# An attention layer on one core: one reduction and one activation over two PSUM banks for two heads, in place of one for each

## Chip, cores and metric

The program runs on one core of a Trainium2 chip. The metric is the device time of one execution in microseconds (us). Of the kernel before, three runs are shown, and one further execution was taken with a profile.

## What is computed

Two transformer layers over 32 batch entries of 384 tokens with 192 features. The change is in the second layer's attention: 12 heads of 16 features, on an input that is quantised to 8 bits, with a softmax that replaces the exponential by a power of two whose fraction is linear:

```
scale = max(|x|) / 127;  xq = clip(round(x / scale), -128, 127) * scale
Q, K, V = xq @ Wq + bq, xq @ Wk + bk, xq @ Wv + bv      # 12 heads of 16
z = (Q @ K.T) * log2(e);  z = z - max(z, over the keys)
p = 2**floor(z) * (1 + z - floor(z));  attn = p / sum(p)
h = h + (attn @ V) @ Wo + bo
h = h + gelu(layernorm(h) @ in_weight.T + in_bias) @ out_weight
```

## The kernel before

The kernel is written engine by engine, with semaphores by hand. Its last block computes the second layer. The work is one `step` for each batch entry b, and each engine has its own `step` (TensorE at line 1983, ScalarE 2142, VectorE 2293, GpSimd 1828, SyncE 1718), with the same nest: `for s in range(9)`, `for k in range(4)`. Three token tiles of 128 by 12 heads make 36 score products of 128 x 384; product n = 4s + k belongs to token tile s mod 3 and head `4 * (s // 3) + k`. A step is a software pipeline over five batch entries: for b the exponentials and the weighing of the values, for b + 1 the scores whose maxima are wanted, for b + 2 queries, keys and their splitting, for b + 3 the quantising, for b - 1 the output projection, the normalisation and the first feed-forward product, for b - 2 the last one. Such other work hangs on fixed values of s and k, nearly all of them with k = 1 or k = 3, so behind the second and the fourth product of an s.

Each product is made twice. `scores` (line 1899, the matmul at 1911) forms S for the batch entry b + 1, with queries as rows, in the banks 0 and 1 of PSUM in turn, and VectorE's `maxima` (line 2226, the reduction at 2230) takes the negative maximum over the keys from it. GpSimd's `maxima_parts` (line 1791) splits these maxima into three fp16 parts, TensorE turns them (`maxima_rows`, 1918), ScalarE copies them out (`copy_rows`, 2140), SyncE stores and loads them as further rows of the stacked operand. `shifted_scores` (line 1921, the matmul at 1933) then forms T for batch entry b, transposed and with the maximum subtracted by the product itself, in the banks 2 and 3 in turn. ScalarE's `weights` (line 2116, the activation at 2122) scales it, adds a constant, cuts at zero and writes it as an int32, whose bits are the power of two as fp32. `weigh_values` (line 1936, matmuls at 1947) multiplies four heads' tiles with the values, for the s before.

TensorE's order within one (s, k) is T, then S, then the other work. S of a product takes the other head of the same pair (`other(k)`), so that T and S that follow one another use different halves of TensorE's rows. The ping-pong over two banks rests on two lines, at 1910 and 1932:

```
if n >= 2 or not first:
    pe.wait_ge(max_ready.sem, max_ready.nth(b, n - 1))
...
if n >= 2 or not first:
    pe.wait_ge(p_ready.sem, p_ready.nth(b, n - 1))
```

So product n waits for the reader of product n - 2, the last one in the same bank. A step runs to the order of each engine's queue; nothing reorders it but the hardware's prefetch of weights. Ahead of the first step, all 36 S of batch entry 0 are made in a loop of their own, where VectorE's loop (from line 2368) puts one piece of the quantising of batch entry 2 behind each of the first four s.

Of the kernel before, what the change touches and what calls it, by code (L numbers as in the profile page):

```python
# [19 lines left out]
NT = 3  # L20
# [90 lines left out]
def tower(nc, x, w_a, w_b, we_a, we_b, w_down_e, wq_a, wq_b, w_down0, w_out1, w_o, consts, params, out):  # L111
# [16 lines left out]
    with ctx:  # L128
# [1502 lines left out]
        s_psum = sig("s_psum", NH * NT)  # L1631
        max_ready = sig("max_ready", NH * NT)
        nm_step = sig("nm_step", 10)
# [5 lines left out]
        sT_psum = sig("sT_psum", NH * NT)  # L1639
        p_ready = sig("p_ready", NH * NT)  # L1640
        pv_done = sig("pv_done", NS)
# [30 lines left out]
        with nc.Block() as block:  # L1672
# [97 lines left out]
            def _(pool):  # L1770
# [20 lines left out]
                def maxima_parts(b, c):  # L1791
                    g = slice(0, GA) if c == 0 else slice(GA, NG)
                    k = 5 * c
                    pool.wait_ge(max_ready.sem, max_ready.nth(b, 24 if c == 0 else 36))
                    if c == 1:
# [76 lines left out]
            def _(pe):  # L1872
# [26 lines left out]
                def scores(b, par_, s, k, first=False):  # L1899

                    n = 4 * s + k
                    st_ = stacks[par_]
                    h = head_at(s, other(k))
                    r = slice((h % 2) * HALF, (h % 2) * HALF + 3 * DH)
                    if n == 0:
                        pe.wait_ge(x_stack.sem, x_stack.nth(b))
                    if n == 24:
                        pe.wait_ge(y_stack.sem, y_stack.nth(b))
                    if n >= 2 or not first:
                        pe.wait_ge(max_ready.sem, max_ready.nth(b, n - 1))  # L1910
                    nc.tensor.matmul(S[n % 2], st_[r, h // 2, cols(s % NT)], st_[r, NG + h // 2, :],  # L1911
                                     start=True, stop=True).then_inc(s_psum.sem, 1)
# [8 lines left out]
                def shifted_scores(b, par_, s, k, first):  # L1921
# [7 lines left out]
                    if n == 24:  # L1929
                        pe.wait_ge(b_maxima.sem, b_maxima.nth(b))  # L1930
                    if n >= 2 or not first:
                        pe.wait_ge(p_ready.sem, p_ready.nth(b, n - 1))
                    nc.tensor.matmul(T[n % 2], st_[r, NG + h // 2, cols(s % NT)], st_[r, h // 2, :],  # L1933
                                     start=True, stop=True).then_inc(sT_psum.sem, 1)

                def weigh_values(b, par_, s, first):

                    j, m = s // NT, s % NT
                    if s == 0:
                        pe.wait_ge(v1_ready.sem, v1_ready.nth(b))  # L1940
                    pe.wait_ge(p_ready.sem, p_ready.nth(b, 4 * s + 4))
                    if m == 0 and (j >= 2 or not first):
# [160 lines left out]
            def _(act):  # L2103
# [12 lines left out]
                def weights(b, s, k, first):  # L2116

                    n = 4 * s + k
                    act.wait_ge(sT_psum.sem, sT_psum.nth(b, n + 1))
                    if k == 0 and (s >= 3 or not first):  # L2120
                        act.wait_ge(pv_done.sem, pv_done.nth(b, s - 2))
                    nc.scalar.activation(pT[n % 12], T[n % 2], ACT.Relu, scale=LOG2E * BITS,  # L2122
                                         bias=cst[:, K_QSC:K_QSC + 1]).then_inc(p_ready.sem, 1)
# [18 lines left out]
                def step(b, par_, first, attn, nxt, n2, f, e):  # L2142
                    q0, q1 = par_, 1 - par_
                    for s in range(NS):
                        for k in range(4):
                            if attn:
                                weights(b, s, k, first)
# [46 lines left out]
            def _(dve):  # L2194
# [31 lines left out]
                def maxima(b, s, k):  # L2226
                    n = 4 * s + k
                    h = head_at(s, other(k))
                    dve.wait_ge(s_psum.sem, s_psum.nth(b, n + 1))
                    nc.vector.tensor_reduce(negmax[:, s % NT, h % 2, h // 2:h // 2 + 1], S[n % 2], AX.X, ALU.max,  # L2230
                                            negate=True).then_inc(max_ready.sem, 1)
# [61 lines left out]
                def step(b, par_, first, attn, nxt, n3, f, e):  # L2293
                    q0, q1 = par_, 1 - par_
                    for s in range(NS):
                        for k in range(4):
                            if nxt:
                                maxima(b + 1, s, k)
# [69 lines left out]
                for s in range(NS):  # L2368
                    for k in range(4):
                        maxima(0, s, k)  # L2370
# [102 lines left out]
```

## Time and profile before

| | us |
|---|---|
| median of three runs | 2820.2 (2818.34 to 2820.68) |
| profiled execution, its own time | 2818.38 |
| its span | 2816.6 |
| TensorE busy | 2417.3 (86%) |
| VectorE busy | 1995.3 (71%) |
| ScalarE busy | 1378.2 (49%) |
| GpSimd busy | 1374.3 (49%) |

Of the page's parts, the busy table above tells how full an engine is on average over stages with different limits. The second layer's attention runs from about 1620 us to the end, some 1200 us. What limits it is read from stretches of that part alone, from the timeline of one step of some 36 us, and from what ended the idle time of each engine.

### The profile page before, as it was taken

The page shows a single profiled execution, that of the slowest core. Times are in us where ns is not written, and L with a number is a line of the kernel's source. Part 1 is how long each engine was busy: PE and PEld are TensorE (multiplying, and loading weights), DVE is VectorE, ACT ScalarE, POOL GpSimd, SP SyncE. Part 2 cuts the span into 40 slices and gives each one's busy share as a digit, 9 for nine tenths or more (in the row PEclk, how much of TensorE's full clock was granted, in tenths as well). Part 3 has the DMA queues.
Part 4 walks back from the last instruction along what each step waited for, and adds up shares of the span by engine and source line. Part 5 has one row for each costly group of instructions (what it writes and reads, how often), then busy time and mean ns, then how long its engine had stood idle before and what let it go on. Part 6 is the DMA issues. An engine that isn't in the chain of part 4 may idle for free. (4 is left out here: it accounts for less than half of the span.)

```text
span 2816.6 us, 61887 instructions
## 1 busy us (share of the span) xinstructions
PE 2417.3 (86%) x16840; PEld 1548.0 (55%) x16841; DVE 1995.3 (71%) x5613; ACT 1378.2 (49%) x2800; POOL 1374.3 (49%) x2193
## 2 busy tenths in 40 slices
PE   4699999999999967999900179999999999999998
PEld 3578887878888745777600024444444444444444
DVE  4678888888888732333358478888888888888883
ACT  2333333333433312444323147676666667676664
POOL 1466767777676744666657423333333333333321
PEclk9899999999999988999955579999999999999999
DMA  4354343443334324555468222222222222222210
GB/s 141 96 135 105 96 102 103 100 105 101 105 96 102 92 72 128 136 129 137 120 213 279 90 74 75 76 76 74 73 76 76 74 77 73 77 77 77 76 50 18
DMA packets 389597, 280.49 MB, mean 100 GB/s; under 512 B 205248, under 2 KB 350688, under 8 KB 389408
## 3 DMA queue, kind: packets, MB, share of 16 engines
q1 hardware_dynamic: 363424, 238.63, 32.0%
q0 software_dynamic: 26112, 41.13, 4.5%
q8 instruction: 28, 0.46, 0.1%
q14 instruction: 33, 0.27, 0.0%
HBM read 105.46 MB, written 133.27 MB: 85 GB/s over the span
## 5 line engine op out<-in xcount | busy, mean ns | idle before, releaser
L2122 ACT ACTIVATE big<-ps,cst 128x384 int32<-128x384 f32 x1152 | 602.6, 577 | 220.5 <-PE ps L1933 218.1
L2230 DVE TENSOR_REDUCE negmax<-ps 128x1 f32<-128x384 f32 x1152 | 580.7, 545 | 139.8 <-PE ps L1911 135.4
L348 PE MATMUL ps<-ffx,wa_hi 128*128 128x384 f16 x1152 | 379.1, 330 | 7.5 <-DVE h L1165 5.2
L1947 PE MATMUL ps<-big 128*32 128x384 f32 x2304 | 246.8, 500 | 0.5 <-ACT big L2122 0.4
L938 ACT ACTIVATE silu<-ps 128x384 f32<-128x384 f32 x192 | 94.1, 490 | 264.1 <-PE ps L348 263.8
L810 PE MATMUL ps<-wdown,gu 128*128 128x192 f32 x1152 | 203.7, 328 | 1.8 <-DVE pos_odd L1136 1.1
L1454 DVE TENSOR_TENSOR gu<-ps,stacks 128x512 f32<-128x512 f32 x56 | 58.8, 1049 | 198.7 <-PE ps L1331 198.7
L348 PEld LDWEIGHTS ps<-ffx,wa_hi 128*128 128x128 f16 x1152 | 112.7, 98 | 147.6 <-issue 82.5
L810 PEld LDWEIGHTS ps<-wdown,gu 128*128 128x128 f32 x1152 | 189.8, 191 | 2.4 <-issue 1.2
L348 PE MATMUL ps<-ffx,wb_hi 128*128 128x384 f16 x576 | 188.8, 328 | 0.0
L348 PE MATMUL ps<-ffx,wb_lo 128*128 128x384 f16 x576 | 188.8, 328 | 0.0
L348 PE MATMUL ps<-ffx,wa_lo 128*128 128x384 f16 x576 | 188.8, 328 | 0.0
L1911 PE MATMUL ps<-stacks 48*128 48x384 f16 x576 | 166.6, 343 | 20.7 <-DMA stacks<-parts_scratch 13.3
L1933 PE MATMUL ps<-stacks 64*128 64x384 f16 x576 | 159.3, 331 | 16.8 <-ACT big L2122 11.6
L1798 POOL TENSOR_SCALAR nmf<-negmax 128x24 f32<-128x24 f32 x64 | 17.0, 266 | 320.2 <-DVE negmax L2230 320.2
L1877 PE MATMUL ps<-id,qnat 128*128 128x128 f16 x192 | 17.2, 229 | 181.4 <-DVE qnat L2214 180.8
L1933 PE MATMUL ps<-gu 64*128 64x384 f16 x576 | 157.4, 331 | 14.0 <-ACT big L2122 13.3
L1911 PE MATMUL ps<-gu 48*128 48x384 f16 x576 | 160.5, 332 | 0.3 <-DVE negmax L2230 0.2
L1343 PE MATMUL ps<-wdown_e,gu 128*128 x896 | 156.4, 328 | 2.4 <-issue 2.4
L1343 PEld LDWEIGHTS ps<-wdown_e,gu 128*128 128x128 f32 x896 | 150.2, 192 | 10.6 <-issue 2.7
L1310 POOL DMA_INDIRECT routed_y_scratch<-hid,owner_even x112 | 108.1, 965 | 63.3 <-issue 27.5
L1824 POOL CAST cx<-qd 128x192 f16<-128x192 f32 x96 | 32.9, 343 | 216.3 <-DVE qd L2245 216.3
(356 smaller groups left out, 6277.2 us busy)
## 6 DMA issues: line engine op xcount, KB each, us to landing
big<-routed_y_scratch SPq DMA_DIRECT2D x32, 576.0 KB, 5.0
h_scratch<-h SPq DMA_DIRECT2D x48, 288.0 KB, 4.7
x16a_scratch<-xh SPq DMA_DIRECT2D x32, 288.0 KB, 2.3
h2r<-h_scratch SPq DMA_DIRECT2D x32, 288.0 KB, 4.8
base_scratch<-h SPq DMA_DIRECT2D x32, 288.0 KB
big<-base_scratch SPq DMA_DIRECT2D x32, 288.0 KB, 3.0
h_even<-h_scratch SPq DMA_DIRECT2D x32, 288.0 KB, 2.7
parts_scratch<-decay SPq DMA_DIRECT2D x96, 96.0 KB, 1.8
```

Of the source, the lines that this page charges most:

```text
L348: last = nc.tensor.matmul(out_, w, a, start=i == 0, stop=i == len(terms) - 1)
L810: last = nc.tensor.matmul(D3[:, t, 0:D], gu[:, j, cols(t)], wdown0[:, j, :], start=j == 0, stop=j == HS0 - 1)
L938: nc.scalar.activation(silu[:, i % 2, :], G[i % 2][:, 0:N], ACT.Silu).then_inc(silu_ready.sem, 1)
L1310: nc.gpsimd.indirect_dma_start(yt_dram[:, :], to, y_tile[p][:, c, :], None).then_inc(y_sent[p].sem, 16)
L1343: last = nc.tensor.matmul(Y4[:, t, 0:D], h_tile[p][j][:, cols(t)], wdown_e[:, bass.ds(e + j, 1), :], start=j == 0, stop=j == 1)
L1454: nc.vector.tensor_tensor(fourth(h_tile[p][0]), by_token(UT[p]), by_token(s_tile[p][0]), ALU.mult).then_inc(hid1_ready.sem, 1)
L1824: nc.gpsimd.tensor_copy(cx16[:, :, 0:DH], c32).then_inc(cx_split.sem, 1)
L1911: nc.tensor.matmul(S[n % 2], st_[r, h // 2, cols(s % NT)], st_[r, NG + h // 2, :], start=True, stop=True).then_inc(s_psum.sem, 1)
L1933: nc.tensor.matmul(T[n % 2], st_[r, NG + h // 2, cols(s % NT)], st_[r, h // 2, :], start=True, stop=True).then_inc(sT_psum.sem, 1)
L1947: last = nc.tensor.matmul(ct[k * 32:k * 32 + 32], v1[par_][m][:, at:at + 2 * DH], pT[(4 * s + k) % 12].bitcast(F32), start=m == 0, stop=m ...
L2122: nc.scalar.activation(pT[n % 12], T[n % 2], ACT.Relu, scale=LOG2E * BITS, bias=cst[:, K_QSC:K_QSC + 1]).then_inc(p_ready.sem, 1)
L2230: nc.vector.tensor_reduce(negmax[:, s % NT, h % 2, h // 2:h // 2 + 1], S[n % 2], AX.X, ALU.max, negate=True).then_inc(max_ready.sem, 1)
```

## The change

The readers of the scores work on pairs of heads. VectorE's `maxima` is called for odd k alone, waits for both products and reduces both banks by one instruction of 128 x 2 x 384 into two values of each partition. ScalarE's `weights` is called for odd k alone and makes both tiles by one activation over the banks 2 and 3. Both semaphores count 18 a batch entry in place of 36. TensorE waits only ahead of the even n, and there for the reader of the whole pair before. S of even n goes to bank 1 and S of odd n to bank 0, so that the lower bank holds the even head.

```
-        max_ready = sig("max_ready", NH * NT)
+        max_ready = sig("max_ready", NH * NT // 2)
-        p_ready = sig("p_ready", NH * NT)
+        p_ready = sig("p_ready", NH * NT // 2)
...
-                    if n >= 2 or not first:
-                        pe.wait_ge(max_ready.sem, max_ready.nth(b, n - 1))
-                    nc.tensor.matmul(S[n % 2], st_[r, h // 2, cols(s % NT)], st_[r, NG + h // 2, :],
+                    if n % 2 == 0 and (n >= 2 or not first):
+                        pe.wait_ge(max_ready.sem, max_ready.nth(b, n // 2))
+                    nc.tensor.matmul(S[1 - n % 2], st_[r, h // 2, cols(s % NT)], st_[r, NG + h // 2, :],
...
-                    if n >= 2 or not first:
-                        pe.wait_ge(p_ready.sem, p_ready.nth(b, n - 1))
+                    if n % 2 == 0 and (n >= 2 or not first):
+                        pe.wait_ge(p_ready.sem, p_ready.nth(b, n // 2))
...
-                    pe.wait_ge(p_ready.sem, p_ready.nth(b, 4 * s + 4))
+                    pe.wait_ge(p_ready.sem, p_ready.nth(b, 2 * s + 2))
...
-                    n = 4 * s + k
-                    act.wait_ge(sT_psum.sem, sT_psum.nth(b, n + 1))
-                    if k == 0 and (s >= 3 or not first):
+                    n = 4 * s + k - 1
+                    act.wait_ge(sT_psum.sem, sT_psum.nth(b, n + 2))
+                    if k == 1 and (s >= 3 or not first):
                         act.wait_ge(pv_done.sem, pv_done.nth(b, s - 2))
-                    nc.scalar.activation(pT[n % 12], T[n % 2], ACT.Relu, scale=LOG2E * BITS,
+                    pair = big[:, n % 12 * N:(n % 12 + 2) * N].bitcast(I32).rearrange("p (t n) -> p t n", t=2)
+                    nc.scalar.activation(pair, ps[:, 2:4, 0:N], ACT.Relu, scale=LOG2E * BITS,
...
-                            if attn:
+                            if attn and k % 2:
                                 weights(b, s, k, first)
...
-                    h = head_at(s, other(k))
+                    g = head_at(s, k) // 2
                     dve.wait_ge(s_psum.sem, s_psum.nth(b, n + 1))
-                    nc.vector.tensor_reduce(negmax[:, s % NT, h % 2, h // 2:h // 2 + 1], S[n % 2], AX.X, ALU.max,
+                    nc.vector.tensor_reduce(negmax[:, s % NT, :, g], ps[:, 0:2, 0:N], AX.X, ALU.max,
...
-                            if nxt:
+                            if nxt and k % 2:
                                 maxima(b + 1, s, k)
...
-                    for k in range(4):
+                    for k in (1, 3):
                         maxima(0, s, k)
```

TensorE's queue at the first pair of s = 4 in a step of an even batch entry (L1979: the last feed-forward product at s = 3; L1933: T; L1911: S; L1947: the values' weighing). Before:

```order
L1979 MATMUL ps<-wout,att 128x192 x3
L1932 REGISTER_ALU
L1933 MATMUL ps<-stacks 128x384 [waits p_ready]
L1910 REGISTER_ALU
L1911 MATMUL ps<-gu 128x384 [waits max_ready]
L1932 REGISTER_ALU
L1933 MATMUL ps<-stacks 128x384 [waits p_ready]
L1910 REGISTER_ALU
L1911 MATMUL ps<-gu 128x384 [waits max_ready]
L1947 MATMUL ps<-big 32x384 [waits ct_free,p_ready]
```

The same place with the change:

```order
L1979 MATMUL ps<-wout,att 128x192 x3
L1932 REGISTER_ALU
L1933 MATMUL ps<-stacks 128x384 [waits p_ready]
L1910 REGISTER_ALU
L1911 MATMUL ps<-gu 128x384 [waits max_ready]
L1933 MATMUL ps<-stacks 128x384
L1911 MATMUL ps<-gu 128x384
L1947 MATMUL ps<-big 32x384 [waits ct_free,p_ready]
```

The four matmuls stand in the same order; the waits of the second T and of the second S are gone, and with them two register instructions.

VectorE's queue from the statistics of the normalisation (s = 3, k = 1) to the transposition of the weighed values (s = 3, k = 3). Before:

```order
L2265 BN_STATS st<-xs 128x6 [waits h4_ready]
L2265 BN_STATS st<-xs 128x6 x2
L2270 BN_AGGR mv<-st 128x2 [waits ln4_stat]
L2270 BN_AGGR mv<-st 128x2 x2
L2229 REGISTER_ALU
L2230 TENSOR_REDUCE negmax<-ps 128x1 [waits s_psum]
L2229 REGISTER_ALU
L2230 TENSOR_REDUCE negmax<-ps 128x1 [waits s_psum]
L2238 REGISTER_ALU [waits cx_ready]
L2239 STREAM_TRANSPOSE qd<-ps 128x384 [waits pv_done]
```

With the change, where the lines are numbered one higher:

```order
L2266 BN_STATS st<-xs 128x6 [waits h4_ready]
L2266 BN_STATS st<-xs 128x6 x2
L2271 BN_AGGR mv<-st 128x2 [waits ln4_stat]
L2271 BN_AGGR mv<-st 128x2 x2
L2230 REGISTER_ALU
L2231 TENSOR_REDUCE negmax<-ps 128x2 [waits s_psum]
L2239 REGISTER_ALU [waits cx_ready]
L2240 STREAM_TRANSPOSE qd<-ps 128x384 [waits pv_done]
```

One reduction with two values a partition stands at the place of the second of the two; nothing else has moved.

## Rows read from the trace of the kernel before

**Rows 1.** Stretches, one steady step: length, busy us of PE, PEld, DVE, ACT, POOL.

```profile
2231.20:2267.11 35.91, 34.72 (x265) 17.09 (x265) 30.01 (x75) 25.21 (x51) 11.74 (x27) 1.00 0.27 74
```

**Rows 2.** The page's costliest groups: busy us, mean ns of one, idle before and releaser.

```profile
L2122 ACT ACTIVATE big<-ps,cst 128x384 int32<-128x384 f32 x1152 | 602.6, 577 | 220.5 <-PE ps L1933 218.1
L2230 DVE TENSOR_REDUCE negmax<-ps 128x1 f32<-128x384 f32 x1152 | 580.7, 545 | 139.8 <-PE ps L1911 135.4
```

**Rows 3.** Timeline (start us, us, engine, line, operation), s = 7, then 8 to 0.

```profile
2248.13 0.49 PE L1911 MATMUL ps<-gu 48*128 48x384 f16 x2
...
2248.53 1.02 DVE L2230 TENSOR_REDUCE negmax<-ps 128x1 f32<-128x384 f32 x2 [0.78 <-PE ps L1911]
...
2251.86 0.49 PE L1911 MATMUL ps<-gu 48*128 48x384 f16 x2
...
2252.27 1.02 DVE L2230 TENSOR_REDUCE negmax<-ps 128x1 f32<-128x384 f32 x2
...
2252.45 1.04 ACT L2122 ACTIVATE big<-ps,cst 128x384 int32<-128x384 f32 x2
...
2253.54 0.33 PE L1933 MATMUL ps<-gu 64*128 64x384 f16 x1
...
2253.89 0.85 PE L1947 MATMUL ps<-big 128*32 128x384 f32 x8
```

**Rows 4.** Timeline, s = 3 to 4.

```profile
2232.46 0.99 DVE L2230 TENSOR_REDUCE negmax<-ps 128x1 f32<-128x384 f32 x2
...
2233.50 0.33 PE L1911 MATMUL ps<-gu 48*128 48x384 f16 x1
...
2233.76 0.85 PE L1947 MATMUL ps<-big 128*32 128x384 f32 x8
```

**Rows 5.** Timeline, s = 5 to 6, and within s = 6.

```profile
2240.62 2.12 ACT L2122 ACTIVATE big<-ps,cst 128x384 int32<-128x384 f32 x4
...
2242.06 0.85 PE L1947 MATMUL ps<-big 128*32 128x384 f32 x8
...
2243.47 1.01 DVE L2230 TENSOR_REDUCE negmax<-ps 128x1 f32<-128x384 f32 x2
...
2244.54 0.33 PE L1911 MATMUL ps<-gu 48*128 48x384 f16 x1
...
2244.81 0.34 PE L348 MATMUL ps<-ffx,wa_hi 128*128 128x384 f16 x1
```

**Rows 6.** Groups of instructions by shape: one operation at two widths.

```profile
L2106 ACT ACTIVATE qT<-ps 128x768 f16<-128x768 f16 x32 | 25.9, 810 | 31.4 <-PE ps L1877 31.4
...
L2127 ACT ACTIVATE ffx<-ps 128x384 f16<-128x384 f32 x32 | 15.7, 490 | 21.3 <-PE ps L1963 21.3
...
L1020 DVE TENSOR_REDUCE rowmax<-ps 64x3 f32<-64x192 f32 x64 | 22.7, 355 | 12.0 <-PE ps L714 9.3
```

**Rows 7.** Timeline, s = 2.

```profile
2262.13 1.02 DVE L2230 TENSOR_REDUCE negmax<-ps 128x1 f32<-128x384 f32 x2
...
2263.07 0.57 DVE L2252 STREAM_TRANSPOSE probT<-cx 128x384 f16<-128x384 f16 x1
...
2263.70 0.26 PE L1956 MATMUL ps<-xh_even,xsT_a 128*128 128x192 f16 x1
```

**Rows 8.** Timeline of the first batch's scores, ahead of the first step.

```profile
1622.85 0.50 PE L1911 MATMUL ps<-stacks 48*128 48x384 f16 x2 [13.26 <-DMA stacks<-parts_scratch]
1623.39 2.17 DVE L2230 TENSOR_REDUCE negmax<-ps 128x1 f32<-128x384 f32 x4 [29.36 <-PE ps L1911]
...
1634.23 4.46 DVE L2230 TENSOR_REDUCE negmax<-ps 128x1 f32<-128x384 f32 x8
...
1641.80 0.96 PE L1911 MATMUL ps<-stacks 48*128 48x384 f16 x2 [0.18 <-DVE negmax L2230]
...
1642.95 0.96 PE L1911 MATMUL ps<-stacks 48*128 48x384 f16 x2 [0.19 <-DVE negmax L2230]
...
1644.99 0.49 PE L1918 MATMUL ps<-id,nm_a 128*24 128x128 f16 x3
```

More of the change, by code:

```diff
@@ L1793, in maxima_parts @@
                     k = 5 * c
-                    pool.wait_ge(max_ready.sem, max_ready.nth(b, 24 if c == 0 else 36))
+                    pool.wait_ge(max_ready.sem, max_ready.nth(b, 12 if c == 0 else 18))
                     if c == 1:
```

## The prediction, made before the changed kernel was run

> **What bounds the kernel now.** Start with the stretches of the attention stage: in the steady part one batch takes 35.91 us, and in one such step TensorE is busy 34.72 us, VectorE 30.01, ScalarE 25.21 [rows 1]. TensorE's busy time counts matmuls that overlap, so it does not prove that TensorE has no gaps; but neither VectorE (84%) nor ScalarE (70%) is full. A cheaper instruction there pays only where TensorE waits for it. Then look at the two instructions that the change merges: 1152 activations at 577 ns and 1152 reductions at 545 ns, two for each of 18 pairs of heads in a step [rows 2]. Last, the timeline of one step, at every pair: which of three things decides when TensorE goes on behind the four matmuls of a pair, namely its own other work, ScalarE's two activations, or VectorE's two reductions. I call the pair by s and the k of its second head, T the transposed scores that ScalarE reads, S the scores that VectorE reads, and "next work" what TensorE runs behind the pair.
>
> The reader is to see in [rows 3] a pair that is bound by ScalarE: two activations from 2252.45 to 2253.49, T of the next pair's second head at 2253.54 (0.05 us later), the next work at 2253.89 (0.35 behind T). In [rows 4, 5] are pairs bound by VectorE: reductions end at 2244.48, S follows at 2244.54 (0.06), the next work at 2244.81 (0.27). A pair that waits for nothing issues its second head 0.16 us behind its first (two S matmuls in 0.49, one lasts 0.33 [rows 3]) and so takes 0.16 + 0.27 = 0.43 us. A reader that has waited starts 0.07 us behind its matmul's end (2248.13 + 0.33, then 2248.53 [rows 3]).
>
> **The change, part by part.** *One instruction instead of two.* A reduction of 192 columns in PSUM takes 355 ns and one of 384 takes 545 [rows 2, 6], so a column is 0.99 ns and 768 columns should take 545 + 380 = 925 ns: D = 0.93 us. For ScalarE a copy of 384 columns takes 490 and one of 768 takes 810 [rows 6], 0.83 ns a column, so the wide one is 577 + 320 = 897 ns: A = 0.90. The two narrow ones take 1.02 and 1.04 together [rows 3], since the second begins before the first has ended. The saving is 0.09 us and 0.14 us a pair, not the 0.15 and 0.26 that their durations suggest. Bounds: above, no gain (1.02 and 1.04); below, for VectorE the bare columns (768 x 0.99 = 0.76) and for ScalarE the 810 ns of the copy. I take 0.93 and 0.90, the values of the same operation, or of the same width, one row away.
>
> *The wait for both banks.* Today a bank is free when its own reader ends, so one bank fills while the other is read. Now TensorE's first T or S waits for the whole wide instruction, and the wide instruction waits for the second matmul. Two costs: the reader starts 0.16 us later where the pair's matmuls set its start (nothing where the reader is late with other work), and the whole pair (0.43) stands behind the release instead of only its second half (0.35 or 0.27). From reader's start to next work: VectorE 1.02 + 0.06 + 0.27 = 1.35 before, 0.93 + 0.06 + 0.43 = 1.42 now; ScalarE 1.04 + 0.05 + 0.35 = 1.44 before, 0.90 + 0.05 + 0.43 = 1.38 now. So a place bound by ScalarE gains 0.06, one bound by VectorE loses 0.07, plus 0.16 where the start moves. Behind a waiting pair stands all later work of TensorE, its queue being in order.
>
> *A step, place by place.* The release now comes 0.16 + 0.33 + 0.07 + 0.93 + 0.06 = 1.55 us after a pair's start. Ten of the 18 pairs have next work (an output projection, a feed-forward product together with the weighing of the values) that lasts longer: nothing. The other eight:
> - s = 8 to s = 0, k = 3 to 1 [rows 3]: the activation starts behind a Gelu at 2252.45, as before, so the next work comes at 2252.45 + 1.38 = 2253.83. The reduction's start moves from 2252.27 to 2251.86 + 0.49 + 0.07 = 2252.42, and 2252.42 + 1.42 = 2253.84. It was 2253.89: **-0.05**. The same pattern stands at s = 0 to 1 (behind the copy of the quantised input) and at s = 7 to 8: **-0.05** each.
> - s = 2, k = 1 [rows 7]: the projection at 2263.70 waits for VectorE's transposition, which stands behind the reductions. Their start moves by 0.16 and they shorten by 0.09: **+0.07**.
> - s = 3 to 4, k = 3 to 1 [rows 4]: the reductions stand behind the normalisation's statistics and start at 2232.46 in any case. 2232.46 + 1.42 = 2233.88 against 2233.76: **+0.12**. VectorE is then 0.06 to 0.09 earlier with what follows, and the next pair, bound by it as well, gives **-0.08** back.
> - s = 5 to 6 [rows 5]: there is no next work but the pair itself. Four activations run back to back from 2240.62. Now ScalarE gives 2240.67 + 1.38 = 2242.05, VectorE about 2242.07, against 2242.06: **0**.
> - s = 6, k = 1 to 3 [rows 5]: VectorE had the low half of the split and a quantisation between pairs, and its chain now arrives about 0.07 later: 2243.54 + 1.42 = 2244.96 against 2244.81: **+0.15**.
>
> Sum: -0.15 + 0.07 + 0.12 - 0.08 + 0 + 0.15 = +0.11, say +0.12 us a step. With 31 steps that have both T and S: **+3.7 us**.
>
> *The first batch's scores.* Ahead of the first step TensorE has nothing but S matmuls, at its half clock (one takes 0.50). Today each bank has its own cycle of matmul and reduction, and a pair takes 1.15 us (1641.80 to 1642.95 [rows 8]). Now the cycle is 0.93 + 0.06 + 0.50 + 0.04 = 1.53. From the first reduction (1623.39) to the ninth pair's (1634.23) VectorE also quantises after every second pair: 10.84 us, against four groups of 2 x 0.93 + 0.60 and again at least 0.60, or the piece of quantising if that is longer, some 12.5: +1.7. From there to the transposition of the maxima at 1644.99 it was 10.76; now 9 x 1.53 - 0.54 + 0.3 = 13.5: +2.8. Everything behind it (rows stored, loaded, first T) follows: **+4.5 us**. This is the firmest term.
>
> *The last batch.* Where no S is left, TensorE waits for activations alone at three or four places, each 0.1 us sooner: **-0.4 us**.
>
> *Nothing:* fewer waits and register instructions in TensorE's queue (between a pair's two heads it issues at 0.16 us, the length of the matmul, so they aren't on the path); the maxima reach GpSimd a tenth later, whose rows are stored and loaded with over 2 us of room; DMAs are unchanged.
>
> **Sum:** 3.7 + 4.5 - 0.4 = +7.8 us on the profiled execution's own 2818.4 (span 2816.6 and 1.8 around it), 2826.2; the median of the three runs shown, 2820.2, is 1.8 above it, so 2828.
>
> **The Trainium skill.** The trace says that the merging saves 0.09 us of VectorE a pair at 84% busy. The Trainium skill (Perfetto Trace Analysis, Optimizing Scalar/DVE Operations) gives some 125 ns of overhead for each VectorE instruction on PSUM; with that saving the four places bound by VectorE would be 0.03 shorter and the result 2824. The same section says that larger operations help a saturated engine, but where VectorE or ScalarE isn't saturated and leaves bubbles on other engines, instructions should rather be broken up; that speaks against this change, as the rows do.
>
> **Rivals.** *Faster (0.13).* One mechanism: the fixed part of an instruction is saved whole, so the reader releases both banks early enough to beat the serialisation. Its place is the seven bound pairs of a step. With D = 0.76 and A = 0.81 four places win 0.17 and three win 0.09 more, 0.95 a step: 31 x (0.12 - 0.95) = -25.7, first batch +1.5, last -0.7, in all -25: 2795. It decides from about -0.31 a step, D and A each some 0.06 shorter than I take. For it: TensorE does wait at these places. Against: the second narrow instruction already hides its fixed part. *Within 0.2% (0.25).* The step's sum of pluses and minuses comes out at zero or a little below and only the first batch's 4 us is seen: 2822 to 2825. My terms are each good to some 0.05 us, eight of them, so 0.15 a step either way is likely. *Slower by much (part of 0.62).* An instruction over two banks costs what two do: +0.09 at four places and +0.14 at three, 0.78 a step: 31 x 0.90 = 28, first batch +6, last 0: +34, 2854; nothing in the trace shows one instruction crossing banks of which I have both widths, so it can't be excluded. *The change isn't what it says:* the order of instructions shows one where two were, so I give that nothing.
>
> **How the numbers follow.** My forecast, slower by some 8 us, has 0.5, the dearer case 0.12, no measurable change 0.25, faster 0.13. The range goes from half way to the cheap bounds (-8 us, 2812) to beyond half way to the dear ones (+26, 2846). A measurement of this kernel tells 0.2%, 5.6 us, from nothing. Faster 0.13, same 0.25, slower 0.62.
>
> **What would show it.** In the new profile: 576 reductions at 0.91 to 0.95 us and 576 activations at 0.88 to 0.92; one transposition of the first maxima about 4.5 us later after the first S; a steady step of 36.0 us; VectorE's busy time in a step down to about 28.6 (18 x 0.93 in place of 36 x 0.504 [rows 2]) and ScalarE's to about 22.6, with TensorE not faster for it. If the first batch's scores grow by under 3 us, the cycle of 1.53 is wrong; if the step falls below 35.6, my claim that the overlap is worth more than the saved instruction is wrong.

## The result, and the profile after

The changed kernel takes 2848.1 us (median of four runs, 2845.03 to 2848.84) against 2820.4 (2818.34 to 2822.02) for the kernel before in runs beside it: ratio 1.0096, 95% interval 1.0080 to 1.0112. It is **slower by 27.6 us**. The forecast, 2828 with 2812 to 2846, had the sign and missed the size. The profiled execution took 2847.65 us, with a span of 2845.7 (before 2816.6) and a mean granted clock of 0.933 (before 0.941).

The page of the changed kernel, its busy times and the two merged instructions, which answer to [rows 2]:

```profile
span 2845.7 us, 59021 instructions
PE 2386.2 (84%) x16840; PEld 1522.1 (53%) x16841; DVE 1994.7 (70%) x5037; ACT 1318.4 (46%) x2224; POOL 1375.2 (48%) x2193
...
L2231 DVE TENSOR_REDUCE negmax<-ps 128x2 f32<-128x768 f32 x576 | 548.6, 952 | 181.0 <-PE ps L1911 172.8
L2123 ACT ACTIVATE big<-ps,cst 128x768 int32<-128x768 f32 x576 | 517.0, 898 | 323.0 <-PE ps L1933 321.6
```

Both instructions are there 576 times. The activation has the forecast duration (0.898 us, 0.90 taken), the reduction is 0.02 us dearer (0.952, 0.93 taken). Their idle time before them grew, on VectorE from 139.8 us to 181.0, on ScalarE from 220.5 to 323.0: the readers are finished sooner and then wait for TensorE. Two steady steps that follow one another, in the columns of [rows 1]:

```profile
2105.94:2142.52 36.58, 34.09 (x266) 16.40 (x265) 29.92 (x57) 23.36 (x32) 11.78 (x27) 1.00 0.27 74
2142.52:2178.98 36.46, 34.10 (x266) 16.34 (x265) 29.90 (x57) 23.41 (x32) 11.80 (x27) 1.00 0.28 74
```

A step takes 36.51 us on average. Before, over the same 26 steps, it took 35.99 (the 35.91 of [rows 1] and 36.09 by turns). The granted clock is 1.00 in these stretches, so the clock has no part in this loss.

The place s = 8 to 0, k = 3 to 1, in the timeline of the changed kernel, which answers to [rows 3]:

```profile
2163.43 0.33 PE L1933 MATMUL ps<-gu 64*128 64x384 f16 x1
2163.43 0.49 PE L1911 MATMUL ps<-stacks 48*128 48x384 f16 x2
...
2164.00 0.96 DVE L2231 TENSOR_REDUCE negmax<-ps 128x2 f32<-128x768 f32 x1 [0.24 <-PE ps L1911]
2164.01 0.89 ACT L2123 ACTIVATE big<-ps,cst 128x768 int32<-128x768 f32 x1
...
2164.96 0.33 PE L1933 MATMUL ps<-stacks 64*128 64x384 f16 x1
...
2165.14 0.34 PE L1911 MATMUL ps<-gu 48*128 48x384 f16 x2
...
2165.31 0.32 PE L1933 MATMUL ps<-stacks 64*128 64x384 f16 x1
2165.57 0.53 PE L1947 MATMUL ps<-big 128*32 128x384 f32 x4
```

The reader is to see two things. Reduction and activation start together and end within 0.06 us of each other (2164.96 and 2164.90): the wide instructions have made both release at one moment. Then look at how the pair behind starts. At 2163.43, where it waits for nothing, T and S start side by side and the next work (the first of the feed-forward products, 2163.86) comes 0.43 us after. At 2164.96, behind the wait, S follows T by 0.18 us, the second T by another 0.17, and the next work comes at 2165.57: **0.61 us** where I had 0.43.

The first batch's scores, which answer to [rows 8]:

```profile
1624.93 0.50 PE L1911 MATMUL ps<-stacks 48*128 48x384 f16 x2 [13.71 <-DMA stacks<-parts_scratch]
...
1649.64 0.96 DVE L2231 TENSOR_REDUCE negmax<-ps 128x2 f32<-128x768 f32 x1 [0.63 <-PE ps L1911]
1650.65 0.50 PE L1911 MATMUL ps<-stacks 48*128 48x384 f16 x2 [1.08 <-DVE negmax L2231]
1651.22 0.96 DVE L2231 TENSOR_REDUCE negmax<-ps 128x2 f32<-128x768 f32 x1 [0.63 <-PE ps L1911]
1652.24 0.50 PE L1911 MATMUL ps<-stacks 48*128 48x384 f16 x2 [1.08 <-DVE negmax L2231]
1652.67 0.49 PE L1918 MATMUL ps<-id,nm_a 128*24 128x128 f16 x3
```

Each engine now waits for the other (0.63 us of idle time ahead of each reduction, 1.08 ahead of each pair of matmuls). The cycle is 1.58 to 1.59 us, with 1.15 before. From the first S to the transposition of the maxima it takes 27.74 us against 22.14.

**Where the 27 us are.** From the first S to the end of the span it was 1193.7 us and is 1220.8. I count a step from its first T to the first T of the next. Of the +27.1, the first batch's scores are +5.6; the first three steps +6.4, nearly all of it in the very first (27.5 us before, 33.2 now); the 26 steady steps +13.5 (26 x 0.52); the next two, the last ones that have both T and S, +1.9; the last batch, which has T alone, -0.4. The first S itself comes 2.1 us later after code that was not changed; between profiles of all kernels here it moves by up to 9.4 us.

### The profile page after: what moved, and what is told of

Same layout as the page of the kernel before. It is cut to its first block and busy times, and to the rows that moved or that the text cites. A ratio compares the mean times of both kernels' runs of the same rounds, so it can differ in the third digit from the quotient of the medians.

```text
span 2845.7 us, 59021 instructions
## 1 busy us (share of the span) xinstructions
PE 2386.2 (84%) x16840; PEld 1522.1 (53%) x16841; DVE 1994.7 (70%) x5037; ACT 1318.4 (46%) x2224; POOL 1375.2 (48%) x2193
## 5 line engine op out<-in xcount | busy, mean ns | idle before, releaser
L2231 DVE TENSOR_REDUCE negmax<-ps 128x2 f32<-128x768 f32 x576 | 548.6, 952 | 181.0 <-PE ps L1911 172.8
L2123 ACT ACTIVATE big<-ps,cst 128x768 int32<-128x768 f32 x576 | 517.0, 898 | 323.0 <-PE ps L1933 321.6
L1947 PE MATMUL ps<-big 128*32 128x384 f32 x2304 | 248.4, 503 | 0.3 <-ACT big L2123 0.3
L1933 PE MATMUL ps<-stacks 64*128 64x384 f16 x576 | 160.2, 333 | 33.1 <-ACT big L2123 23.2
L1933 PE MATMUL ps<-gu 64*128 64x384 f16 x576 | 154.9, 329 | 31.7 <-ACT big L2123 26.0
L1911 PE MATMUL ps<-stacks 48*128 48x384 f16 x576 | 129.5, 341 | 37.8 <-DVE negmax L2231 24.1
L1911 PE MATMUL ps<-gu 48*128 48x384 f16 x576 | 131.2, 334 | 6.2 <-DVE negmax L2231 6.2
```

Source lines behind the costliest of these rows:

```text
L1911: nc.tensor.matmul(S[1 - n % 2], st_[r, h // 2, cols(s % NT)], st_[r, NG + h // 2, :], start=True, stop=True).then_inc(s_psum.sem, 1)
L1947: last = nc.tensor.matmul(ct[k * 32:k * 32 + 32], v1[par_][m][:, at:at + 2 * DH], pT[(4 * s + k) % 12].bitcast(F32), start=m == 0, stop=m ...
L2123: nc.scalar.activation(pair, ps[:, 2:4, 0:N], ACT.Relu, scale=LOG2E * BITS, bias=cst[:, K_QSC:K_QSC + 1]).then_inc(p_ready.sem, 1)
L2231: nc.vector.tensor_reduce(negmax[:, s % NT, :, g], ps[:, 0:2, 0:N], AX.X, ALU.max, negate=True).then_inc(max_ready.sem, 1)
```

## The experiments

The question behind them: is the lost overlap what costs (a pair waits for the whole reader, and the reader for the whole pair), or the wide instructions themselves, or the order in which TensorE feeds them? The expectations give the numbers of each theory in turn. Where a timeline is quoted, the place s = 8 to 0 is quoted, being the same code in each kernel; line numbers move by one to three with the edits.

**One half of the change each.** First the activation alone, with S and the maxima as before. Of the diff of the change it holds

```
-        p_ready = sig("p_ready", NH * NT)
+        p_ready = sig("p_ready", NH * NT // 2)
...
-                    if n >= 2 or not first:
-                        pe.wait_ge(p_ready.sem, p_ready.nth(b, n - 1))
+                    if n % 2 == 0 and (n >= 2 or not first):
+                        pe.wait_ge(p_ready.sem, p_ready.nth(b, n // 2))
```

and the lines in `weights`; the reduction alone holds the same for `max_ready`, the exchanged S banks and the lines in `maxima`.

> Only the activations are merged; the reductions stay narrow and keep their two banks in turn. Theory 1 (the loss sits where VectorE bounds, since its wide reduction of 0.96 us delays S and S then starts a whole matmul, 0.17 us, behind T): a place bound by ScalarE has 0.90 + 0.05 + 0.43 = 1.38 us from the activation's start to the next work against 1.44, three such places in a step, so a step of about 35.9 us against 36.0 and 2815 to 2820 us in all; the first batch's scores as before (22.1 us from the first S to the turning of the maxima). Theory 2 (any merged instruction costs its share, because both banks are blocked at once): about half the loss, a step of 36.25 and some 2829 us.

> Only the reductions are merged; activations stay narrow. Theory 1: nearly the whole loss is here: a step of 36.5 us, the first batch's scores 27.7 us instead of 22.1, the first steps later by the same 6 us or so, in all 2845 to 2851 us. Theory 2: a step of about 36.25, and with the first batch 2836 to 2840 us.

Measured: 2834.09 us, ratio 1.0042 (1.0030 to 1.0054), step 36.20, for the activation alone; 2841.25, 1.0064 (1.0049 to 1.0078), step 36.20, for the reduction alone, which also has the first batch's +5.6. From the first S to the end they lose 9.4 and 17.7 us, together 27.1 of 27.1: the two halves add up, and neither needs the other to do harm. For the activation alone the second theory's number was the nearer, for the reduction alone the result lies between the two. By my own sum the activation alone should have gained 0.06 us at each place that ScalarE bounds. Its timeline at s = 8 to 0 says why it loses:

```profile
2262.85 0.89 ACT L2123 ACTIVATE big<-ps,cst 128x768 int32<-128x768 f32 x1
...
2263.80 0.33 PE L1933 MATMUL ps<-gu 64*128 64x384 f16 x1
...
2263.98 0.44 PE L1911 MATMUL ps<-stacks 48*128 48x384 f16 x2
...
2264.15 0.32 PE L1933 MATMUL ps<-gu 64*128 64x384 f16 x1
...
2264.40 0.85 PE L1947 MATMUL ps<-big 128*32 128x384 f32 x8
```

The activation took 0.89 us where two had taken 1.04, but from its start to the next work it is 1.55, against 1.44 before [rows 3]. The bank of the first head's S had been free since 2263.23, but this S stands behind the waiting T in TensorE's queue, and starts 0.18 behind it. The saved 0.15 us of the activation and more is lost in the pair.

**The overlap without the saving.** The kernel before, with its 1152 + 1152 narrow instructions, but with the waits of the change:

```
-                    if n >= 2 or not first:
-                        pe.wait_ge(p_ready.sem, p_ready.nth(b, n - 1))
+                    if n % 2 == 0 and (n >= 2 or not first):
+                        pe.wait_ge(p_ready.sem, p_ready.nth(b, n))
...
-                    act.wait_ge(sT_psum.sem, sT_psum.nth(b, n + 1))
+                    act.wait_ge(sT_psum.sem, sT_psum.nth(b, n + 2 - n % 2))
```

and the same for S and its reader. Both readers of a pair are also called one behind the other at the odd k, where the wide instruction stands in the changed kernel.

> The two narrow instructions of a pair stay, but they wait for both matmuls and TensorE waits for both of them, as in the changed kernel: the lost overlap without the saved instruction. Theory 1: against the changed kernel a pair of reductions takes 1.02 to 1.03 us in place of 0.96 and a pair of activations 1.04 in place of 0.90; with five or six bound places a step of 36.5 + 0.4 = 36.9 us, the first batch's scores 28.9 us, in all about 2862 us. Rival (the time lies in the instruction over two banks itself, not in the overlap): no slower than the kernel before, 2820 us.

Measured: 2890.55 us, ratio 1.0236 (1.0222 to 1.0251), step 37.58, the first batch's scores 28.8 us. So the pair-wise wait alone, in this order of TensorE's, costs 66 us, and the merged instructions win back about 40 of them (1.0236 to 1.0096). Waiting by pairs is what costs, and more than I had put it (I had expected 2862 and a step of 36.9). The wide instructions themselves are no cost: with equal waits they are a gain. How much of the cost hangs on the order in which the pair is fed, the next run shows.

**The order inside a pair.** If a pair behind a wait is slow because T and S alternate and start one behind the other, two T and then two S should mend it. The edit in TensorE's step:

```
-                            if attn:
-                                shifted_scores(b, par_, s, k, first)
-                            if nxt:
-                                scores(b + 1, 1 - par_, s, k)
+                            if k % 2 and attn:
+                                shifted_scores(b, par_, s, k - 1, first)
+                                shifted_scores(b, par_, s, k, first)
+                            if k % 2 and nxt:
+                                scores(b + 1, 1 - par_, s, k - 1)
+                                scores(b + 1, 1 - par_, s, k)
```

> The changed kernel, with TensorE's order within a pair T, T, S, S in place of T, S, T, S: activations start 0.16 us sooner, and behind a late S only one further matmul stands instead of three. Theory 1: where VectorE bounds, from the release to the next work 0.06 + 0.27 us in place of 0.18 + 0.43, so 0.2 us less at four or five places, a step of 35.7 to 35.9 us, and 2825 to 2832 us in all (the first batch's scores unchanged at 27.7 us). Rival (the order within the pair doesn't matter, the release alone does): 36.5 us a step and 2848 us.

Measured: 2827.17 us, ratio 1.0011 (1.0002 to 1.0020), step 35.86. The timeline at s = 8 to 0:

```profile
2260.47 0.96 DVE L2233 TENSOR_REDUCE negmax<-ps 128x2 f32<-128x768 f32 x1 [0.16 <-PE ps L1911]
...
2261.52 0.34 PE L1933 MATMUL ps<-gu 64*128 64x384 f16 x2 [0.20 <-ACT big L2125]
...
2261.72 0.34 PE L1911 MATMUL ps<-stacks 48*128 48x384 f16 x2
...
2261.99 0.85 PE L1947 MATMUL ps<-big 128*32 128x384 f32 x8
```

Two T share one start and 0.34 us (they use the two halves of TensorE's rows), then two S: the next work comes 0.47 behind the first T, in place of 0.61. The order takes back 24 of the 28 us without touching a wait or a reader's instruction. What is left is the first batch's scores (27.75 us, as in the change, 5.6 more than before); the steady step is even 0.13 us shorter than before.

**Controls for the order, and the first batch.** From here on the kernels leave out the first layer's DMA transpositions: the same bytes are loaded untransposed, so the output isn't the reference's. The second layer is as named, instruction for instruction. A control shows what the omission is worth.

> The control for the runs that follow. The kernel before, with the transpositions by DMA in the first layer left out: the same bytes are loaded untransposed, so the first layer works on other numbers. Its second layer is the one of the kernel before, instruction for instruction. Expected: the same steady step (36.0 us), the same 22.1 us from the first S to the turning of the first maxima, and from the first S to the end 1194 us; the total may differ from 2820 us by whatever the plain loads give in the first layer.

Measured: 2821.70 us, ratio 0.9990 (0.9981 to 0.9999), step 36.0, scores 22.15 us. The omission costs or gives nothing to speak of; I compare with this 0.9990.

For the first batch, whose T banks are still free, pairs of S go to the banks 0-1 and 2-3 in turn, so that the second pair fills while the first is read:

```
+                    bank = 2 * (n // 2 % 2) if first else 0
+                    if n % 2 == 0 and (n >= 4 or not first):
+                        pe.wait_ge(max_ready.sem, max_ready.nth(b, n // 2 - (1 if first else 0)))
+                    nc.tensor.matmul(ps[:, bank + 1 - n % 2, 0:N],
```

> Transpositions left out as in the control. The changed kernel (order T, S, T, S) with the four banks for the first batch's scores alone. Theory: 18 to 19 us from the first S to the turning of the maxima in place of 27.7; the steady step stays at 36.5 us; total about 27 - 9 = 18 us above the control. If the slower start of the first steps (5 us more than steady steps would give, with TensorE at its half clock) came from the thin work of those scores, it goes too: 13 us above the control.

> Transpositions left out as in the control. The changed kernel with the order T, T, S, S, and the first batch's scores in the banks 0, 1 and 2, 3 in turn (the latter pair is idle until the first T), so TensorE fills one pair of banks while the other is reduced. The two gains are at different places and should add: those scores take 18 to 19 us from the first S to the turning of the maxima in place of 27.7, the step is 35.9 us, and the total 5 to 7 us below the control. Rival (the first batch's scores are hidden behind the loads of the first step): no better than 3 us above the control.

> Transpositions left out as in the control. The kernel before (narrow instructions, each bank by itself) with the order T, T, S, S. If the order itself, and not the merging, makes what the run with T, T, S, S won against the changed kernel (0.65 us a step), the kernel before gains as well: a step of 35.5 to 35.8 us and 6 to 15 us below the control. If it only repairs the merged kernel's pair behind a wait, nothing changes here, or the second T, which waits for the second activation, now holds both S: 36.0 to 36.4 us a step, 0 to 12 us above the control. I hold the second for likelier.

Measured, with the change and four banks: 2837.32, ratio 1.0052 (1.0037 to 1.0067), scores 17.50 us, step 36.52. With two T and two S in a row as well: 2812.02, **0.9965** (0.9951 to 0.9978), scores 17.50, step 35.86. With the narrow instructions of before and only the new order: 2844.53, 1.0064 (1.0051 to 1.0078), step 36.69. The first two came as expected, some 17 us above the control and 7 below it. In the timeline with four banks the reductions run back to back and TensorE waits 0.36 us ahead of a pair, not 1.08:

```profile
1636.54 5.27 DVE L2234 TENSOR_REDUCE negmax<-ps 128x2 f32<-128x768 f32 x6
...
1639.27 0.50 PE L1912 MATMUL ps<-stacks 48*128 48x384 f16 x2 [0.36 <-DVE negmax L2234]
1640.14 0.50 PE L1912 MATMUL ps<-stacks 48*128 48x384 f16 x2 [0.37 <-DVE negmax L2234]
1640.57 0.49 PE L1919 MATMUL ps<-id,nm_a 128*24 128x128 f16 x3
```

Six reductions take 5.27 us, 0.88 each, so that the wide instruction does save time where it is never kept waiting; the loss of 5.6 us became a gain of 4.6. The third run is the control that matters most. The order is no good in itself: it costs the narrow version 0.7 us a step, more than I expected (36.0 to 36.4), and gains the wide one 0.65. Its trace shows where: at s = 8 to 0, 0 to 1 and 7 to 8 the second T waits for the second activation and starts 0.33 to 0.35 us behind the first, and both S stand behind it (the first S 0.50 to 0.54 us behind the first T, where in the kernel before it started 0.00 to 0.18 behind). These places lose 0.22, 0.12 and 0.12 of the 0.70 us.

**S ahead of T.** VectorE is the fuller engine (29.9 us a step, ScalarE 23.4). In the next kernel both S come first, then both T; the rest is as in the change:

```
+                            if k % 2 and nxt:
+                                scores(b + 1, 1 - par_, s, k - 1)
+                                scores(b + 1, 1 - par_, s, k)
+                            if k % 2 and attn:
+                                shifted_scores(b, par_, s, k - 1, first)
+                                shifted_scores(b, par_, s, k, first)
```

> Transpositions left out as in the control. The changed kernel with the order S, S, T, T. Theory (what counts is what stands behind the later release): VectorE's wide reduction (0.96 us) ends after ScalarE's activation (0.90), so with S first both T wait for VectorE's release as well, and the activation starts 0.16 us later: a step between that of T, T, S, S (35.86 us) and that of the changed kernel (36.51), some 36.1 to 36.3 us; from the first T to the end 1172 to 1182 us (changed kernel 1189, T, T, S, S 1166). Rival (any order that puts two matmuls of a kind side by side does the same): 35.9 us a step and 1166 us.

Measured: 2814.55 us, ratio 0.9966 (0.9953 to 0.9979), step **35.46**. I had expected 36.1 to 36.3 and was wrong by 0.6 to 0.8 us. The place s = 8 to 0:

```profile
2249.77 0.34 PE L1911 MATMUL ps<-gu 48*128 48x384 f16 x2
...
2249.95 0.33 PE L1933 MATMUL ps<-stacks 64*128 64x384 f16 x2
2250.18 0.96 DVE L2233 TENSOR_REDUCE negmax<-ps 128x2 f32<-128x768 f32 x1
...
2250.36 0.89 ACT L2125 ACTIVATE big<-ps,cst 128x768 int32<-128x768 f32 x1
...
2251.20 0.34 PE L1911 MATMUL ps<-stacks 48*128 48x384 f16 x2
...
2251.39 0.34 PE L1933 MATMUL ps<-gu 64*128 64x384 f16 x2
...
2251.66 0.53 PE L1947 MATMUL ps<-big 128*32 128x384 f32 x4
```

The reduction starts 0.41 us after the pair's start (0.57 in the change, since there the second S ends the pair), ends at 2251.14, and S goes at 2251.20. The activation, 0.18 later, ends at 2251.25, in time for the T at 2251.39. From the reduction's start to the next work it is 1.48, and from the pair's start to the next work 1.89, against 2.14 in the change (2163.43 to 2165.57).

**Is the activation alone mended by the order, and the narrow version by S first?**

> Transpositions left out as in the control. Activations merged, reductions narrow with each bank by itself, order T, T, S, S. Theory: both T are released at once by one activation, so no S is held by a second release as in the kernel before with this order (36.7 us a step), and the narrow reductions keep their overlap and the first batch's 22.1 us: a step of 35.7 to 35.9 us, 3 to 9 us below the control. Rival (the order T, T, S, S only suits a kernel in which both kinds are merged, since the second narrow S waits for its own reduction): 36.2 us or more a step, 6 us or more above the control.

> Transpositions left out as in the control. The kernel before, narrow instructions, with the order S, S, T, T. Theory (two of a kind in a row suit merged instructions, which release both banks at once; with narrow ones the second S waits for the second reduction and holds both T): as with T, T, S, S, a step of 36.4 to 36.8 us, 12 to 25 us above the control. Rival (S first is good in itself, since VectorE is the fuller engine): a step of 35.5 to 35.8 us, 6 to 17 us below the control, and the merging was then never needed.

Measured: the activation alone with two T, two S: 2829.41 us, ratio 1.0022 (1.0013 to 1.0031), step 36.25, no better than with the old order (36.20), as the rival had it. Its narrow reductions still have single waits, as in the control of the kernel before; the order suits a kernel whose readers are both wide. The kernel before with two S, two T: 2821.57, 1.0002 (0.9993 to 1.0011), step 36.07, no difference, which neither of the expected cases was. Place by place the two orders differ: it gains 0.08 to 0.10 us at each of s = 8 to 0, 0 to 1 and 7 to 8, in all 0.25 us a step, and loses 0.32 at s = 4 to 6, so the even result is two effects that cancel. With the same order, S, S, T, T, the wide readers are at 0.9966 and the narrow ones at 1.0002: this 0.36%, some 10 us, is what merging both readers is worth once TensorE's order suits it, though its first batch's scores still take 5.6 us longer.

**The best version.** The change, two S and two T in a row, and four banks for the first batch.

> Transpositions left out as in the control. The changed kernel with the order S, S, T, T (35.46 us a step) and the four banks for the first batch's scores (17.5 us from the first S to the turning of the maxima in place of 27.7). Theory: the two add, 2814.5 - 10.2 = 2804 us, 17 us below the control's 2821.7. Rival (with the faster step the first batch's scores no longer stand on the path, or a later load ends last): 2810 us or more.

Measured: 2802.22 us, ratio **0.9933** (0.9920 to 0.9947), where 2804 was expected. Two steps in one stretch:

```profile
1763.61:1834.59 70.98, 66.50 (x530) 32.53 (x529) 58.40 (x114) 46.59 (x64) 23.53 (x55) 1.00 0.28 77
```

A step is 35.47 us on average over 26, the first batch's scores 17.50. Against the control's 0.9990 it is 0.57% faster, some 16 us, in a place where the change as it stands is 27.6 slower. With the first layer's transpositions in it this version wasn't run. Nor were narrow readers with four banks, so how much of the four banks' gain the kernel before would have had as well is not known.

## Why the prediction was wrong in size

*The frame held.* TensorE waits at a few of the 18 pairs, its queue is in order, and the release of both banks at once costs more than the saved instruction gives. I said that a step below 35.6 would refute this; it was 36.51, above the 36.0 I forecast. That holds for the order T, S, T, S alone: with S, S, T, T the same wide readers come to 35.47.

*The step that failed* is the term "from reader's start to next work": 1.42 for VectorE and 1.38 for ScalarE. They measured **1.57** (2164.00 to 2165.57, and 2152.01 to 2153.58 at s = 5 to 6) and **1.55**. Two parts of it were off. I took 0.43 us for the pair, from a pair that waits for nothing. Behind a wait it takes 0.51 to 0.63 in this order, as the changed kernel, and the activation alone, show; with two of a kind in a row it takes 0.43 to 0.47, but for a few steps. And the reduction is 0.952, not 0.93. For ScalarE this turns a gain of 0.06 into a loss of 0.11. The working took the price of a pair that starts freely for one that has waited.

*Place by place*, the loss in us of a step, forecast and measured (from one "next work" to the next, mean of 26 steps of each kernel):

| place | forecast | measured |
|---|---|---|
| s = 8 to 0 [rows 3] | -0.05 | +0.17 |
| s = 0 to 1 | -0.05 | -0.01 |
| s = 7 to 8 | -0.05 | +0.01 |
| s = 2 [rows 7] | +0.07 | +0.08 |
| s = 3 to 4 [rows 4] | +0.12 | +0.13 |
| s = 4 | -0.08 | -0.07 |
| s = 5 to 6 [rows 5] | 0 | +0.12 |
| s = 6, k = 1 to 3 [rows 5] | +0.15 | +0.09 |
| sum | +0.11 | +0.52 |

Two places carry most of the difference, s = 8 to 0 (+0.22) and s = 5 to 6 (+0.12). Both are places where the pair has to wait for whole readers of both kinds and takes 0.52 to 0.63 us. The other rows came within 0.06. At s = 3 to 4 the timeline is as the prediction worked it out, the reduction behind the statistics, then a pair of 0.59:

```profile
2143.78 0.93 DVE L2231 TENSOR_REDUCE negmax<-ps 128x2 f32<-128x768 f32 x1
...
2144.60 0.33 PE L1933 MATMUL ps<-gu 64*128 64x384 f16 x1
...
2144.77 0.34 PE L1911 MATMUL ps<-stacks 48*128 48x384 f16 x2
2144.94 0.32 PE L1933 MATMUL ps<-gu 64*128 64x384 f16 x1
2145.19 0.53 PE L1947 MATMUL ps<-big 128*32 128x384 f32 x4
```

From the reduction's start it is 1.41, as forecast, although the pair takes 0.59: here T follows the reduction's start by 0.82, ahead of its end at 2144.71, because T waits for ScalarE alone, whose activation was long over (2142.56 + 0.90). Where only one reader is late, the other kind's matmuls go first and hide part of the pair. At s = 6 the +0.15 came out at 0.09, probably because VectorE's chain is less late against a step that has itself become later at s = 5 to 6.

*The first batch's scores* were the term that I called the firmest: +4.5 forecast, +5.6 measured, with a cycle of 1.53 forecast and 1.58 to 1.59 measured. Right in kind, 1.1 us short; four banks remove it.

*What I had not counted at all*: the first steps, +6.4 us beyond the scores, where I had only the steady step's excess (3 x 0.12). The granted clock in stretches of 5 us, of the kernel before and then of the changed one, each beginning some 20 us behind its first T:

```profile
1669.00:1674.00 5.00, 4.84 (x32) 1.30 (x24) 4.97 (x14) 3.66 (x8) 1.27 (x5) 1.00 0.45 114
1674.00:1679.00 5.00, 3.85 (x24) 1.21 (x27) 4.60 (x12) 3.00 (x7) 0.84 (x3) 0.91 0.38 106
1679.00:1684.00 5.00, 4.73 (x34) 1.30 (x30) 2.90 (x8) 3.28 (x7) 2.54 (x6) 0.75 0.24 75
1684.00:1689.00 5.00, 4.66 (x44) 2.20 (x41) 4.04 (x9) 4.70 (x10) 4.68 (x8) 1.00 0.21 67
```

```profile
1677.00:1682.00 5.00, 3.14 (x24) 0.93 (x22) 4.14 (x8) 2.86 (x4) 1.55 (x5) 0.77 0.49 120
1682.00:1687.00 5.00, 4.01 (x24) 0.83 (x27) 3.67 (x8) 2.06 (x4) 0.89 (x2) 0.50 0.23 67
1687.00:1692.00 5.00, 3.92 (x24) 0.61 (x20) 3.58 (x5) 2.61 (x3) 1.07 (x6) 0.50 0.22 61
1692.00:1697.00 5.00, 4.46 (x36) 1.50 (x32) 3.24 (x6) 3.23 (x6) 2.50 (x3) 0.86 0.21 61
```

Before, the clock dips to 0.75 in one stretch; now it stands at 0.50 (1.2 of 2.4 GHz) for two whole ones, behind three stretches in which TensorE was busy 2.71, 4.22 and 3.14 of 5 us (before, in the three at the same distance, 3.91, 4.50 and 4.84). At the half level an S takes 0.50 us, at the full one 0.33. That the clock makes up all of the 6.4 us isn't shown: with two T and two S the half clock stood there as well, and only 1.8 us were lost; with four banks 2.7 of the 6.4 came back. The first step alone took from 27.5 to 34.1 us over the kernels here, 30.4 with narrow readers and S, S, T, T and 32.1 in the best version, so its length doesn't go by the merging alone. Why the clock stays low longer wasn't settled.

*The last batch* came as forecast, -0.4 us. But the two steps ahead of it, the last ones with S, lost 0.6 and 1.3 us, where I had 0.12 for each; which place loses it there wasn't looked at.

*The sum* was +7.8 and is +27.1 from the first S on: the 26 steady steps 10.4 more than forecast, the first three 6.0, the two behind the steady ones 1.7, the first batch's scores 1.1. So half of the miss lies in the steady steps, where the pair behind a wait was priced too low, and a third in the first steps, which I priced like any other and whose cause stays open.

*The rivals.* In number the "dearer" one (2854) was nearest, but its mechanism, an instruction over two banks that costs what two do, isn't what happened: 0.952 and 0.898 are below the 1.02 and 1.04 of two. Faster, by a reduction of 0.76, was refuted by the profile page's row alone. The Trainium skill (Perfetto Trace Analysis, Optimizing Scalar/DVE Operations) says that where VectorE or ScalarE isn't saturated but makes bubbles elsewhere, breaking instructions up may get the work done sooner. That had the sign of this change right. The runs show that it doesn't decide it: with S, S, T, T the same wide instructions are 0.36% ahead of the narrow ones, at an equally unsaturated VectorE (82% in the best version, 58.40 of 70.98 us).

*VectorE's busy time* was forecast to fall to 28.6 us a step and is 29.9, though its reductions did shrink by 32.1 us in all (1.0 us a step, where I had 1.4). Most of the reason stands in the last section.

## What to carry to other kernels

Before merging two readers of a two-bank ping-pong, price what stands behind the release, not what the reader takes: here the merge saved 0.07 and 0.14 us a pair, and the pair-wise wait alone, with the old order of matmuls, cost 66 us in all. If a group of matmuls will stand behind a wait, read its cost from a row where it has waited, not from one where it ran freely. If the readers are merged, reorder their producer with them: the matmuls of one reader together, those of the fuller engine first, and a second pair of banks wherever one is free.

## What the runs showed of the hardware

Matmuls on different rows of TensorE start side by side when nothing waits (T and S both at 2163.43). When the first of them has waited, it depends on the second. In the changed kernel the second is an S with a wait of its own, and it starts 0.08 to 0.20 us behind T at every place where TensorE had stood idle, even if its own wait was long over (2263.80 and 2263.98 with the activation alone). In the kernel with two T in a row the second T has no wait of its own, and it starts 0.003 to 0.006 us behind the first at all of those places; so do the two S of the first batch's pairs, behind 1.08 us of waiting. The third matmul uses the same rows as the second and starts 0.17 to 0.20 us behind it in either order. So a pair that has waited takes 0.43 to 0.47 us in the one order, but for a few steps, and 0.51 to 0.63 in the other. That the second wait itself makes the delay fits all of these, but no run takes away that wait and nothing else; nor did a run tell apart why it is 0.08 at some places (2174.92 and 2175.01 at s = 2) and 0.18 at others.

One operation of VectorE that the change doesn't touch became dearer, since it moved. It multiplies the weighed values by the reciprocals of the sums. The groups of instructions, before and then after:

```profile
L2245 DVE TENSOR_TENSOR qd<-qd,sinv 128x192 f32<-128x192 f32 x96 | 35.3, 368 | 0.1
```

```profile
L2246 DVE TENSOR_TENSOR qd<-qd,sinv 128x192 f32<-128x192 f32 x96 | 55.7, 580 | 0.1
```

The timeline shows what it met:

```profile
2170.05 0.91 POOL L1789 TENSOR_TENSOR decay<-silu,decay 128x384 f16<-128x384 f32 x1
...
2170.08 1.09 DVE L2246 TENSOR_TENSOR qd<-qd,sinv 128x192 f32<-128x192 f32 x1
```

Of the 96, 29 start while such a multiplication of GpSimd's runs, most of them 0.03 us after its start, and take 1.09 us (one of them 1.03); most of the others take 0.35. All 29 end 0.21 to 0.22 us behind the end of GpSimd's instruction. In the kernel before, 26 of them started near the end of a conversion of GpSimd's (0.32 us after its start, of 0.50), took 0.39 or 0.40 and ended 0.21 behind it too. In the kernel with two T in a row VectorE is the first of the two (2158.77 against 2158.82): it takes 0.35, and GpSimd's multiplication 1.07 in place of 0.91. So of these two instructions the one that comes second waits for the other; what they share, the traces don't say. It cost VectorE 20.4 of the 32.1 us that the merging saved it, off the path (the other 11 went over many small groups that I did not follow): an engine's busy time is no measure of what a change to it was worth.
